# Attention pieces of a group in a fixed interleaved order, and two-head maximum tiles masked on VectorE

## The diff under test

`interleave`, with its costs and its pace for the last group, goes. Each group's pieces come in the order of one string of 72 letters: S a piece of scores, P a piece of products, M a maximum piece. The string holds 20 S, 10 P and 42 M, as many as before, and pieces that don't exist at the first and last groups are dropped. On the two-head tiles that end on the diagonal (7 of a group's 41: four of 2 x 256 columns, three of 2 x 128), TensorE no longer adds the mask; VectorE runs one fused add-and-maximum for each head, and signals behind the second.

```diff
--- before.py
+++ after.py
@@ -117,8 +117,6 @@
 DIAG = [n for n, (c, blocks) in enumerate(STEPS) if blocks[0][0] >= 4 * c]
 ENDS = [max(n for n, st in enumerate(STEPS) if st[0] == c) for c in range(S // CH)]
 LEAD = 11
-PARTS_COST = 900
-LAST_PACE = 0.7
 LAG = 3
 PSLOTS = 5
 CONSTS = 15
@@ -141,27 +139,24 @@
     return u * NITEM - 1 + i, (i - 1) % MRING
 
 
-def interleave(first, ahead, lead):
-
-    main = []
-    for n in range(NST):
-        if n >= LAG:
-            main.append(("products", 0, n - LAG, 4 * COLS[n - LAG]))
-        elif not first:
-            main.append(("products", -1, NST + n - LAG, 4 * COLS[NST + n - LAG]))
-        main += [("scores", 0, (n, pair), COLS[n] + P * len(STEPS[n][1]) * (n in DIAG)) for pair in range(2)]
-    items = [(1, i) for i in range(LEAD, NITEM)] if ahead else []
-    items += [(2, i) for i in (range(LEAD) if lead else [ROWS_AT])] if ahead else []
-    cost = [PARTS_COST if i == ROWS_AT else MAXT[i - (i > ROWS_AT)][3] * MAXT[i - (i > ROWS_AT)][5] + 64 for _, i in items]
-
-    whole, done, out, spent = sum(m[3] for m in main) * (1 if lead else LAST_PACE), 0, [], 0
-    for m in main:
-        out.append(m[:3])
-        done += m[3]
-        while items and (spent + cost[0] / 2) * whole <= done * (sum(cost) + spent):
-            spent += cost.pop(0)
+GROUP = "MPMMPSMMSMPMMSSMMMSSMMPMSMMSPMMSMPMM" \
+        "SMSMMPMSMMMMSSMPMMSPMMSSMMPMMSMSMMSM"
+
+
+def group_order(t):
+
+    scores = [(n, pair) for n in range(NST) for pair in range(2)]
+    items = [(t + 1, i) for i in range(LEAD, NITEM)] + [(t + 2, i) for i in range(LEAD)]
+    products = [(t - 1, n) for n in range(NST - LAG, NST)] + [(t, n) for n in range(NST - LAG)]
+    out = []
+    for kind in GROUP:
+        if kind == "S":
+            out.append(("scores", t, *scores.pop(0)))
+        elif kind == "P":
+            out.append(("products", *products.pop(0)))
+        else:
             out.append(("maximum", *items.pop(0)))
-    return out + [("maximum", *x) for x in items]
+    return [w for w in out if w[1] >= 0 and (w[0] != "maximum" or w[1] < QUADS or w[1:] == (QUADS, ROWS_AT))]
 
 
 def work_order():
@@ -175,11 +170,8 @@
         order += [("maximum", *x) for x in early[given:due]]
         given = max(given, due)
     for t in range(QUADS):
-        for kind, a, b in interleave(t == 0, t + 1 < QUADS, t + 2 < QUADS):
-            if kind == "scores":
-                order.append((kind, t, *b))
-            else:
-                order.append((kind, t + a, b))
+        for w in group_order(t):
+            order.append(w)
     return order + [("products", QUADS - 1, n) for n in range(NST - LAG, NST)]
 
 
@@ -1083,12 +1075,14 @@
                     return
                 qb, u, pair, n, k0, keys = max_tile(i)
                 dst = mx[s][:, u, pair:pair + n, qb:qb + 1] if k0 == 0 else mx2[s][:, u, pair:pair + n, qb - 4:qb - 3]
-                if n == 1 and masked_tile(qb, k0, keys):
+                if masked_tile(qb, k0, keys):
                     dve.wait_ge(s_const, CONSTS)
                     dve.wait_ge(max_read, at - 1 + MRING)
-                    nc.vector.tensor_tensor_reduce(out=mshown[at % 2][:, 0:keys], in0=m_bank[bank][:, 0:keys], in1=ahead[:, CH - keys:], scale=1.0,
-                                                   scalar=LOWEST, op0=ALU.add, op1=ALU.max, accum_out=dst.rearrange("p h q -> p (h q)")
-                                                   ).then_inc(max_read, 1)
+                    for hh in range(n):
+                        cols = slice(hh * keys, (hh + 1) * keys)
+                        last = nc.vector.tensor_tensor_reduce(out=mshown[at % 2][:, cols], in0=m_bank[bank][:, cols], in1=ahead[:, CH - keys:], scale=1.0,
+                                                              scalar=LOWEST, op0=ALU.add, op1=ALU.max, accum_out=dst[:, hh, :])
+                    last.then_inc(max_read, 1)
                     return
                 nc.vector.tensor_reduce(dst, m_bank[bank][:, 0:n * keys].rearrange("p (n k) -> p n k", n=n), AX.X, ALU.max
                                         ).then_inc(max_read, 1)
@@ -1349,16 +1343,11 @@
                                         ).then_inc(max_filled, 1)
                     return
                 qb, u, pair, n, k0, keys = max_tile(i)
-                masked = masked_tile(qb, k0, keys) and n > 1
-                rows, half = slice(u * HALF, u * HALF + ROWS_MAX), slice(u * HALF, (u + 1) * HALF)
+                rows = slice(u * HALF, u * HALF + ROWS_MAX)
                 tile = m_bank[bank][:, 0:n * keys].rearrange("p (n k) -> p n k", n=n)
                 for hh in range(n):
                     last = nc.tensor.matmul(tile[:, hh, :], Qs[s][rows, pair + hh, qb * P:(qb + 1) * P], Ks[s][rows, pair + hh, k0:k0 + keys],
-                                            start=(hh == 0), stop=not masked and hh == n - 1)
-                if masked:
-                    for r in range(2):
-                        last = nc.tensor.matmul(tile[:, :, keys - P:], unit[half, r], causal[half, r].unsqueeze(1).to_broadcast([HALF, n, P]),
-                                                start=False, stop=(r == 1))
+                                            start=(hh == 0), stop=(hh == n - 1))
                 last.then_inc(max_filled, 1)
 
             def scores(t, n, pair):
```

## The program it belongs to

```python
# x: (2, 1024, 512), 32 heads, hd = 16
xn = layernorm(x)
qkv = einsum('bsd,od->bso', xn, w_qkv) + b_qkv          # q, k, v: (B, S, H, hd)
scores = einsum('bqhd,bkhd->bhqk', q, k) / sqrt(hd) + alibi
scores = where(causal, scores, -1e9)
attn = softmax(scores, axis=-1)
s = einsum('bhqk,bkhd->bqhd', attn, v).reshape(B, S, D) @ w_out.T + b_out
g = silu(down(silu(gate(xn)) * up(xn)))                  # octonion ternary linears
out = x + s * g
```

## Where the time went without the edit

| what | value |
|---|---|
| median of three runs | 923.6 us (923.01 to 928.58) |
| profiled execution: its own time, its span | 927.89 us, 926.1 us |
| TensorE matmul busy | 838.8 us (91%), 6162 instructions |
| VectorE busy | 624.0 us (67%), 1459 instructions |
| ScalarE busy | 482.0 us (52%), 631 instructions |
| feed-forward stage, 400 to 450 us: TensorE, VectorE busy | 47.42 us, 23.13 us of 50 |
| mean duration of one mask matmul of the two-head tiles (L1360, x224) | 268 ns |
| GpSimd busy | 113.0 us (12%) |
| DMA | 80.00 MB, mean 86 GB/s |

### Profiler output for the unedited kernel

One profiled execution on the slowest core, in us unless ns is written; L12 is line 12 of the kernel. 1 busy time (PEld: TensorE's weight loads), 2 busy tenths in 40 slices (PEclk: granted clock), 3 DMA queues, 4 the chain that ended last, 5 costly groups with the idle time before them and its releaser, 6 DMA issues.

```text
span 926.1 us, 16075 instructions
## 1 busy us (share of the span) xinstructions
PE 838.8 (91%) x6162; PEld 373.8 (40%) x6162; DVE 624.0 (67%) x1459; ACT 482.0 (52%) x631; POOL 113.0 (12%) x124
## 2 busy tenths in 40 slices
PE   5799989999999999998999998999999898997965
PEld 4344444444444334343333434333443433332422
DVE  5365786633241562552888888889888888882398
ACT  4443265342232221222687777778777777778410
POOL 3123131222030220220000000000000000000042
PEclk9999999999999999999799999999999999999988
DMA  6725322253002001000022221122222111262757
GB/s 199 214 103 170 126 70 80 103 129 86 35 1 80 12 1 46 1 2 35 12 73 71 61 70 42 56 62 73 72 60 71 51 53 55 72 189 88 241 202 295
DMA packets 68198, 80.00 MB, mean 86 GB/s; under 512 B 26631, under 2 KB 38919, under 8 KB 67609
## 3 DMA queue, kind: packets, MB, share of 16 engines
q1 hardware_dynamic: 67992, 78.71, 26.8%
q0 software_dynamic: 128, 0.27, 0.2%
HBM read 46.95 MB, written 31.73 MB: 85 GB/s over the span
## 4 chain that ended last, share of the span: by engine, by line
PE 66%; DVE 11%; issue 8%; DMA 7%; ACT 4%; SPq 4%; POOL 0%; ACTq 0%; DVEq 0%
PE psum L1400 12%; PE psum L1356 10%; PE psum L1423 9%; PE psum L1424 8%; DVE mx L1093 6%; PE psum L1434 4%; PE psum L1376 4%; PE psum L1435 4%; ACT probs L814 4%; PE psum L1255 2%; DMA o_scr<-osum 2%; PE psum L1257 2%; PE psum L1256 2%; PE psum L1360 2%; DMA r_scr<-den 1%
## 5 line engine op out<-in xcount | busy, mean ns | idle before, releaser
L814 ACT ACTIVATE probs<-psum,exp_scale 128x1024 f32<-128x1024 f32 (+1 forms) x320 | 311.0, 1029 | 90.9 <-PE psum L1385 58.3
L1093 DVE TENSOR_REDUCE mx<-psum 128x1 f32<-128x512 f32 (+2 forms) x368 | 219.0, 648 | 27.6 <-PE psum L1360 16.1
L1356 PE MATMUL psum<-QKs 51*128 51x512 f16 (+3 forms) x768 | 186.7, 333 | 19.9 <-DVE mx L1093 8.7
L1089 DVE CUSTOM_DVE_ANT_0 mshown<-psum,ahead 128x384 bf16<-128x384 f32 (+2 forms) x288 | 156.4, 583 | 19.5 <-PE psum L1356 16.2
L1400 PE MATMUL psum<-probs,Vs 128*32 128x512 f32 (+3 forms) x1536 | 162.9, 512 | 1.9 <-ACT probs L814 1.6
L1376 PE MATMUL psum<-QKs 53*128 53x512 f16 (+3 forms) x768 | 148.7, 330 | 15.8 <-ACT probs L814 14.6
L1423 PE MATMUL psum<-X,room 128*128 128x512 f16 (+1 forms) x352 | 133.9, 380 | 0.0
L1424 PE MATMUL psum<-X,room 128*128 128x512 f16 (+1 forms) x352 | 133.4, 379 | 0.0
L1356 PEld LDWEIGHTS psum<-QKs 51*128 51x128 f16 x768 | 51.8, 93 | 168.7 <-DVE mx L1093 72.0
L839 ACT ACTIVATE room<-psum,gate_half 128x512 f32<-128x512 f32 (+1 forms) x44 | 30.2, 687 | 112.4 <-PE psum L1424 112.3
L1123 DVE SCALAR_TENSOR_TENSOR room<-room,psum 128x512 f32<-128x512 f32 (+1 forms) x44 | 30.2, 687 | 72.9 <-ACT room L839 72.9
(11 more groups left out here) (150 smaller groups left out, 977.3 us busy)
## 6 DMA issues: line engine op xcount, KB each, us to landing
o_scr<-osum SPq DMA_DIRECT2D x32, 256.0 KB, 3.1
QKs<-q_scr SPq DMA_DIRECT2D x96, 64.0 KB
QKs<-k_scr SPq DMA_DIRECT2D x96, 64.0 KB
q_scr<-qk_stage SPq DMA_DIRECT2D x16, 256.0 KB, 2.2
k_scr<-qk_stage SPq DMA_DIRECT2D x16, 256.0 KB, 2.2
v_scr<-v_stage SPq DMA_DIRECT2D x16, 256.0 KB, 2.0
Vs<-v_scr SPq DMA_DIRECT2D x16, 256.0 KB
g_scr<-room SPq DMA_DIRECT2D x16, 256.0 KB, 2.0
```

The source lines that it names most:

```text
L814: nc.scalar.activation(probs[n % PSLOTS][:, 2 * pair:2 * pair + 2, 0:COLS[n]], s_bank[pair][:, :, 0:COLS[n]], ACT.Exp, scale=exp_scale[:, ...
L1089: nc.vector.tensor_tensor_reduce(out=mshown[at % 2][:, 0:keys], in0=m_bank[bank][:, 0:keys], in1=ahead[:, CH - keys:], scale=1.0, scalar=L ...
L1093: nc.vector.tensor_reduce(dst, m_bank[bank][:, 0:n * keys].rearrange("p (n k) -> p n k", n=n), AX.X, ALU.max).then_inc(max_read, 1)
L1356: last = nc.tensor.matmul(tile[:, hh, :], Qs[s][rows, pair + hh, qb * P:(qb + 1) * P], Ks[s][rows, pair + hh, k0:k0 + keys], start=(hh == ...
```

## On the chip

Run time went down by 2.9%.

The changed kernel takes 898.12 us in the median (896.58 to 902.81), against 923.31 us of the kernel before on the same chip: a ratio of 0.9705, 95% interval 0.9672 to 0.9739. The medians lie 25.2 us apart, where the prediction had 11.5 and a range that ended at 900; the interval of the ratio stands for 24 to 30 us.

The account below looks back on a forecast made before the run. It took TensorE and VectorE as a coupled pair, VectorE becoming tighter at 24.7 us a group; 0.6 us in each of 14 groups, about 9 us, plus 2.5 us in the feed-forward stage: 923.6 - 11.5 gives 912 us, range 900 to 927.

Parts of the forecast that it names:

- The feed-forward stage, 2.5 us: In the feed-forward stage, TensorE busy 47.4 of 50 us, 22 mask matmuls on 11 two-head tiles go: 2.5 us gained.
- VectorE becomes the tighter engine, with a floor of 24.7 us a group: In each repeating group, VectorE's work rises from 23.7 to 24.7 us, above TensorE's 22.9 and under the group's 26.8 us.
- the price of the moved mask: On a group's seven two-head tiles, VectorE's added work: four from 0.645 to 0.76 us, three 0.34 to 0.52, about +1.0 us.
- TensorE was put at 22.9 us a group: In each group, TensorE loses 14 mask matmuls of about 0.11 us, 1.5 us, and falls from 24.4 to 22.9 us.
- Half of VectorE's 3.1 us idle time goes, leaving 1.5: In each group, VectorE's idle time halves: 24.7 + 1.5 = 26.2 us, a gain of 0.6 us in each of 14.
- scores spread apart: In each group, scores spread apart, with the lighter TensorE, were expected to halve VectorE's 3.1 us of idle time.
- Nothing for the first and last groups: At the attention's ends: the last group has no maxima and is paced by ScalarE, so no gain was put there.
- The way to slower: In each group, VectorE's idle stays 3.1 us, group 27.8 us, about 935 us in all; slower by over 1% had 0.15.

## Afterwards

### Why the prediction was wrong

The prediction had the right sign and the right engine, and less than half of the size: 912 us forecast, 898.12 us measured, below the range of 900 to 927. The main cause of the outcome is the order. With the order alone, the mask left on TensorE, the kernel took 904.32 us (ratio 0.9786); with the mask alone it took 917.81 us (0.9928); both together 898.12 us (0.9705). What the order does is keep VectorE fed: its idle time in a group fell from 3.18 to 1.82 us by the order alone, and to 1.19 us with the mask moved as well, where it is busy for 24.11 of 25.30 us.

- **The feed-forward stage, 2.5 us: right.** From the first maximum matmul to the last feed-forward matmul it took 134.3 us before and 131.8 after. The 22 mask matmuls that went out of a stage in which TensorE was the limit were worth 0.11 us each.
- **VectorE becomes the tighter engine, with a floor of 24.7 us a group: right engine, floor too high.** VectorE was busy for 24.11 us of a group, 0.6 us below this floor, so 8 us over 14 groups: the largest miss of the sum. The step that failed is the price of the moved mask, put at 1.0 us a group and measured at 0.48 (24.11 - 23.63). The prediction took 0.38 us for a fused pass on 256 columns and 0.26 on 128, from record durations less a few hundredths; from start to start they take 0.34 and 0.21 us. It also took 0.645 us for the plain reduction of a tile of 2 x 256 columns, half of a record of 1.29 for two, but the next instruction starts 1.20 us behind the start of that pair, so 0.60 each. Four tiles at 2 x 0.34 - 0.60 and three at 2 x 0.21 - 0.34 make 0.6 us; why the busy time grew by 0.1 less is not resolved. TensorE was put at 22.9 us a group and came out at 23.21; it was not the limit.
- **Half of VectorE's 3.1 us idle time goes, leaving 1.5: too little.** 1.19 us is left. This was a guess, not read from rows, and it missed by 0.3 us a group, 4 us in all. The trace before could have said more: each group showed six holes on VectorE, 2.78 us together, every one ended by TensorE, 1.13 us of it on mask matmuls. Moving the mask alone took away 0.90 us of idle time and added 0.53 us of work, so it paid 0.36 us a group; the other holes needed the order.
- **Why the order helps, "scores spread apart": at most half of the mechanism.** With the mask on VectorE, the new places of the scores with the old places of the products took 959.84 us, slower than the kernel before. The old places of the scores with the new places of the products took 912.33 us, 5.5 of the 19.7 us that the whole order gives; the rest comes only with both. What ties them is that products write one accumulator bank that ScalarE copies out between scores, in its own order: a product right behind a copy-out waits if it comes too early against the scores ahead of that copy-out. With one such product put back to its old place, two maximum pieces earlier, the changed kernel took 916.32 us. The product waited 0.34 us and two pieces of scores stood behind it, so 2.85 us passed from the start of one maximum matmul to the start of VectorE's work on the next tile. The ring of three tiles is 1.85 us of that work (3 x 0.62), and VectorE was dry for 1.11 us in each group.
- **Nothing for the first and last groups: some 2 us missed.** From the last feed-forward matmul to the last copy-out the gain is 23.3 us, 2 more than 14 groups at 1.5. It comes at the end: the last two intervals between the groups' first copy-outs, the second of which has hardly any maximum pieces, went from 51.85 to 46.99 us together. The order alone gives 47.42 us there, the mask alone 51.22.
- **The way to slower did not come.** It had the fixed order leave 3.1 us idle and a group of 27.8 us. Orders that do so exist: two other strings of the same letters took 949.60 and 959.84 us, with groups of 27.94 and 28.21 us where the granted clock stayed at 1.00.

How much of the order's part each single place in the string gives was not resolved. Neither was what the distance between the two scores of a step is worth by itself: the run that put them side by side also moved them against the products.

### What to carry to other kernels

Where one engine in program order feeds two others through a ring, look at the longest time from one piece that it fills for the pacing engine to the pacing engine's start on the next, waits included, and compare it with what the ring holds in that engine's time: here 2.85 against 1.85 us gave a hole of 1.11 us. Count the pacing engine's idle time hole by hole and read what ended each; price new work on it, and the work it replaces, from start to start of like instructions, not by record durations. And treat places as a joint choice: new places of scores with old places of products were slower than the old order by 35 us, some 21 of them in groups in which the clock fell.

### What the runs showed of the hardware

The granted clock of TensorE fell behind waits for the copy-out in some groups and not in others. In the run with the scores side by side it was 0.50 from 650 to 656 us, right after a stretch of 5 us in which TensorE was busy for 2.88 us, with one wait of 2.12 us in it. In the string with new places of scores and old places of products it was 0.50 from 627 to 632 us, after a wait of 0.97 us and another of 0.93 nine microseconds earlier. Eight product matmuls then took 1.71 to 1.94 us instead of 1.09. The same waits did not always bring it down: eight of 14 groups in the first of these runs, and six of 14 in the second, ran at 1.00 throughout. In the changed kernel a wait of 1.11 us came in each group and the clock stayed at 1.00 in all 14. The half rate is the lower of the two levels, 1.2 of 2.4 GHz: the Trainium skill, "TensorE: Matmul & The Clock Gate", section "What's actually happening", says that the gate knows just these two rates, and the windows of these runs agree, with 0.50 and 1.00 wherever a window lies within one level.

In these traces fused add-and-maximum passes of VectorE on PSUM, one behind the other, start 0.61 us apart on 512 columns, 0.34 on 256 and 0.21 on 128, where their records last 0.69, 0.42 and 0.28 us.
